# An eight-core Mamba, FFN and attention kernel: first tile in halves of 256 tokens, single warming products, another order of calls

## The chip, the cores and the metric

The kernel runs on the 8 cores of one Trainium2 chip. Every core gets its inputs and writes its part of the output; no core talks to another during the run. The metric is the time of the slowest core in microseconds of device time. A core has a matrix engine (TensorE, PE in the profile, with its weight loads as PEld), VectorE (DVE), ScalarE (ACT), GpSimd (POOL) and SyncE (SP), which here only starts transfers. Each engine runs its own list of instructions in order and waits on semaphores for the others.

## The reference, cut to what matters

The input is 2 sequences of 1024 tokens of width 128. Two layers of a Mamba block come first, then a feed-forward layer with ternary weights, a layer of attention with an exponential decay, and a layer of 16 experts of which 4 are chosen for each token. The Mamba block is where the change lies in its core:

```python
zxbcdt = u @ in_w.T
z, xBC, dt = jnp.split(zxbcdt, [D_INNER, D_INNER + CONV_DIM], axis=-1)
dt = jax.nn.softplus(dt + dt_bias)
xBC = conv_general_dilated(xBC, conv_w, ..., [(D_CONV - 1, 0)], feature_group_count=CONV_DIM)   # 4 taps, causal
xBC = jax.nn.silu(xBC + conv_b)
xh, Bm, Cm = jnp.split(xBC, [D_INNER, D_INNER + D_STATE], axis=-1)
state = dA_t * state + (dt_t * x_t) * B_t;  y_t = state @ C_t      # over the tokens
y = (y + Dp * xh) * jax.nn.silu(z)
y = y * rsqrt(mean(y * y) + EPS) * rms_w
return y @ out_w.T                                                  # added to the layer's input
```

D_INNER is 256 (4 heads of 64), D_STATE 64, CONV_DIM 384, so xBC has 384 channels: x0 and x1 (128 each) and B with C (64 and 64).

## The kernel before, in words

Each core computes the Mamba layers, the feed-forward layer and the keys of all 1024 tokens of its sequence, and the attention's output and the experts for 256 tokens of its own. The Mamba part is cut into tiles n of 512 tokens (0 and 1 are layer 0, 2 and 3 layer 1) and each tile into 4 chunks of 128 tokens; chunks are numbered g = 0 to 15 over both layers.

For a tile, VectorE and ScalarE normalise the input (`stats`, `rstd`, `normed`), TensorE turns it (`turn_in`), ScalarE applies scale and bias (`affine`) and gives u. TensorE then projects: `project_dt` (time steps), `project_x(n, i)` with i = 0 for x1, 1 for B and C, 2 for x0 (lines 545 to 553), and `project_z(n, i)` for the gate (line 564), which writes the two PSUM banks that projections 0 and 1 have used and so waits until all taps of that part are done (`conv_step[i]`). ScalarE's `leave` (line 1116) takes a projection out of PSUM with the newest tap's weight and the bias, and VectorE's `convolution(n, i, k)` (line 1556) adds the other three taps k = 0, 1, 2, each on 512 tokens. Three silu calls on ScalarE (`silu_x0`, `silu_x1`, `silu_bc`, lines 1147 to 1169) give x, B and C, each counted in `silu_step`; `scaled_x` gives D times x, counted in `xsd_ready`; `silu_z` the gate.

The time steps go through `softplus_in`, `softplus` and `softplus_out`; GpSimd's `steps(g)` spreads them over a matrix, TensorE's `differences(g)` (line 572) sums them, ScalarE's `between(g)` takes the exponential L, `sums(n)` and `decays(n)` give the decays of a chunk. A chunk itself is, on TensorE, `chunk_front(g)` (line 578: the product of B and C and turns of x and B; the first of a tile waits for that tile's silu calls), then on VectorE `chunk_front(g)` (line 1570: gm, xdt, btok), on GpSimd `masked(g)` and `decayed(g)`, on TensorE `chunk_back(g)` (line 591), on VectorE `chunk_back(g)` (line 1579), and then `turn_y`, `take_y`, `project_out` and `residual` with `squares` and `gated_rstd` for the norm. GpSimd's `fade` multiplies the state by the chunk's decay, and the states link the chunks of a layer in a row. The statistics of tile 2 need the residuals of chunks 0 to 3, those of tile 3 the residuals of 4 to 7.

The feed-forward layer works on two tiles of 512 tokens: `ffn_turn`, `ffn_high`, `ffn_low`, `ffn_up`, `gelu`, `hidden_squares`, `ffn_down`, `ffn_sums`, `ffn_out`. The attention makes key weights for 6 blocks of earlier tokens (`keys`, `key_weights`, `clip_weights`) and sums the values with them (`gather`), works 8 blocks of the core's own tokens (`own_block`, `own_decay`, `own_now`, `own_past`, `clip_own`, `weigh_values`, `scan_own`, `join_own`), puts the two together (`past`, `past_sums`, `past_values`, `own_inverse`, `gate_own`, `out_own`) and projects (`att_out`). The experts come last.

ScalarE's functions come from table sets; `tables(name)` loads one (line 1172). `stay_warm` (line 772) is a product of two constants, 128 by 128, into a bank that nobody reads: it only keeps TensorE at work. With its second argument it waits for `L_ready`, the count of exponentials.

There is no scheduler at run time. Each engine's list is written out as calls one after another: GpSimd's from line 417, TensorE's from line 814, ScalarE's from line 1298, VectorE's from line 1958. The order of these calls, and the waits inside them, set the order of all the work.

## Time and profile before

| | us |
|---|---|
| median of 3 runs (lowest, highest) | 201.01 (200.73, 203.94) |
| the profiled execution | 202.43 |
| its span on the slowest core, core 6 | 200.6 |
| spans of the other cores | 198.0 to 199.5 |
| granted TensorE clock, mean over the span | 0.988 on core 6, 0.994 to 1.000 on the others |
| busy on core 6: PE, DVE, ACT, POOL | 186.5, 155.6, 128.7, 90.4 |

The span runs from the first to the last instruction of a core; the time of an execution has some more around it. The granted clock is a share of TensorE's full clock of 2.4 GHz: a share of 0.5 is 1.2 GHz. Every view but the list of cores is of one core, and the first line of the groups below says which.

### The profile page before, as it was taken

The page shows a single profiled execution, that of the slowest core. Times are in us where ns is not written, and L with a number is a line of the kernel's source. Part 1 is how long each engine was busy: PE and PEld are TensorE (multiplying, and loading weights), DVE is VectorE, ACT ScalarE, POOL GpSimd, SP SyncE. Part 2 cuts the span into 40 slices and gives each one's busy share as a digit, 9 for nine tenths or more (in the row PEclk, how much of TensorE's full clock was granted, in tenths as well). Part 3 has the DMA queues.
Part 4 walks back from the last instruction along what each step waited for, and adds up shares of the span by engine and source line. Part 5 has one row for each costly group of instructions (what it writes and reads, how often), then busy time and mean ns, then how long its engine had stood idle before and what let it go on. Part 6 is the DMA issues. An engine that isn't in the chain of part 4 may idle for free.

```text
span 200.6 us, 3525 instructions; the slowest of 8 cores (198.0 to 200.6 us)
## 1 busy us (share of the span) xinstructions
PE 186.5 (93%) x1116; PEld 146.9 (73%) x1116; DVE 155.6 (78%) x445; ACT 128.7 (64%) x308; POOL 90.4 (45%) x124
## 2 busy tenths in 40 slices
PE   7799999999999999999899999999999899678990
PEld 3556868867678886776699765878777699577880
DVE  3478589868799679985888986537769989985983
ACT  2257987986659948888663556925468359924440
POOL 4045577465679647739489400870015323400000
PEclk9969999999999999999999999999999999999998
DMA  5799990000000000000000000000000000000000
GB/s 85 188 261 292 233 340 29 0 3 2 0 0 3 2 0 3 2 0 0 0 5 0 0 0 3 0 0 0 5 2 0 0 3 0 0 0 3 0 0 26
DMA packets 3704, 7.47 MB, mean 37 GB/s; under 512 B 1507, under 2 KB 1763, under 8 KB 3559
## 3 DMA queue, kind: packets, MB, share of 16 engines
q1 hardware_dynamic: 3687, 7.26, 13.4%
q8 instruction: 9, 0.15, 0.3%
q14 instruction: 8, 0.07, 0.1%
HBM read 7.12 MB, written 0.13 MB: 36 GB/s over the span
## 4 chain that ended last, share of the span: by engine, by line
PE 68%; DVE 15%; ACT 9%; DMA 3%; issue 3%; SPq 1%; DVEq 0%; ACTq 0%
PE p_y L608 5%; PE p_diff L576 5%; PE turn L553 5%; PE turn L731 4%; PE p_ds L613 3%; PE p_out L632 3%; DMA x<-in_x 3%; PE p_y L601 2%; ACT L1172 2%; PE turn L569 2%; PE turn L718 2%; PE p_gt L586 2%; PE p_ds L809 2%; DVE w L1802 2%; PE p_gt L676 2%
## 5 line engine op out<-in xcount | busy, mean ns | idle before, releaser
L1567 DVE SCALAR_TENSOR_TENSOR acc<-turn,par,acc 128x511 f32<-128x511 f32 (+2 forms) x36 | 26.2, 744 | 3.7 <-ACT acc L1125 3.3
L311 POOL TENSOR_TENSOR st<-a,cst 128x512 f32<-128x512 f32 x16 | 17.5, 1102 | 17.2 <-DVE a L1552 11.0
L336 POOL TENSOR_TENSOR mt<-gm,L 128x512 f32<-128x512 f32 x16 | 20.4, 1273 | 10.0 <-DVE gm L1575 6.0
L397 POOL TENSOR_TENSOR w<-run,w 128x512 f32<-128x512 f32 x8 | 10.6, 1327 | 30.0 <-DVE run L1796 30.0
L1172 ACT ACT_TABLE_LOAD x16 | 20.5, 1283 | 0.3
L576 PE MATMUL p_diff<-st,cst 128*128 128x512 f32 x32 | 16.6, 602 | 0.1
L608 PE MATMUL p_y<-xdt,mt 128*128 128x64 f32 x128 | 16.1, 268 | 0.0
L608 PEld LDWEIGHTS p_y<-xdt,mt 128*128 128x128 f32 x128 | 15.6, 192 | 0.0
L553 PE MATMUL turn<-u,win 128*128 128x512 f32 x24 | 13.7, 665 | 0.4 <-DVE raw L1540 0.4
L345 POOL TENSOR_TENSOR xdec<-xdt,decay 128x256 f32<-128x256 f32 x16 | 10.2, 642 | 6.8 <-DVE btok L1577 6.8
L1138 ACT ACTIVATE L<-p_diff 128x512 f32<-128x512 f32 x16 | 9.5, 591 | 4.1 <-PE p_diff L576 3.9
L632 PE MATMUL p_out<-wout,yT 128*128 128x128 f32 x64 | 10.8, 291 | 0.5 <-ACT yT L1194 0.2
L632 PEld LDWEIGHTS p_out<-wout,yT 128*128 128x128 f32 x64 | 8.5, 190 | 3.6 <-ACT yT L1194 2.9
L355 POOL TENSOR_TENSOR faded<-state,decay 128x256 f32<-128x256 f32 x14 | 9.0, 645 | 4.4 <-DVE state L1599 4.4
L378 POOL TENSOR_TENSOR hsq<-hid 128x512 f32<-128x512 f32 x4 | 4.1, 1040 | 14.8 <-ACT hid L1219 14.8
L1796 DVE TENSOR_TENSOR_SCAN run<-keep,w 128x514 f32<-128x514 f32 x8 | 10.4, 1302 | 0.1
L613 PE MATMUL p_ds<-xdec,btok 128*128 128x256 f32 x32 | 10.4, 407 | 0.0
L1252 ACT ACTIVATE ew<-turn 128x512 f32<-128x512 f32 x9 | 5.4, 596 | 7.5 <-PE turn L719 5.7
L731 PE MATMUL turn<-vt,ew 128*128 128x129 f32 x72 | 9.8, 275 | 0.0
L1125 ACT ACTIVATE acc<-turn,par 128x512 f32<-128x512 f32 x12 | 9.2, 773 | 0.8 <-PE turn L553 0.8
L731 PEld LDWEIGHTS turn<-vt,ew 128*128 128x128 f32 x72 | 9.3, 192 | 0.5 <-DVE ew L1739 0.2
L1194 ACT ACTIVATE yT<-p_out 128x256 f32<-128x256 f32 x16 | 6.0, 378 | 5.3 <-PE p_out L622 5.1
(291 smaller groups left out, 535.5 us busy)
## 6 DMA issues: line engine op xcount, KB each, us to landing
watt<-in_watt SPq DMA_DIRECT2D x1, 1536.0 KB
win<-in_win SPq DMA_DIRECT2D x2, 322.0 KB, 4.9
x<-in_x SPq DMA_DIRECT2D x2, 256.0 KB, 4.4
wvn<-in_wvn SPq DMA_DIRECT2D x1, 512.0 KB
wo<-in_wo SPq DMA_DIRECT2D x1, 512.0 KB
gproj<-in_gproj SPq DMA_DIRECT2D x1, 512.0 KB
uproj<-in_uproj SPq DMA_DIRECT2D x1, 512.0 KB
dproj<-in_dproj SPq DMA_DIRECT2D x1, 512.0 KB
```

What stands on the lines that cost most here:

```text
L311: v.tensor_tensor(st[g % 2][:, :, :], a[n % 2][:, c, :].unsqueeze(2).broadcast_to([P, NH, Q]), tri.unsqueeze(1).broadcast_to([P, NH, Q]), ...
L336: v.tensor_tensor(mt[g % 2][:, :, :], gm[g % 2][:, :].unsqueeze(1).broadcast_to([P, NH, Q]), L[g % 2][:, :, :], ALU.mult).then_inc(mt_read ...
L397: v.tensor_tensor(w4[f_][:, 2:, 1:], run[f_][:, :, 0:OWN], w4[f_][:, 2:, 1:], ALU.add).then_inc(ab_ready, 1)
L553: mm(turns[XBANK[i]][:, :], win[:, n // NT, lo:lo + P], u[:, :], start=True, stop=True).then_inc(x_full[i], 1)
L576: mm(p_diff[:, :, :], low, st[g % 2][:, :, :], start=True, stop=True).then_inc(diff_full, 1)
L608: last = mm(p_y[:, 0, h, :], mt[b][:, h, :], xdt[b][:, h, :], start=False, stop=True, skip_group_check=True)
L613: mm(p_ds, btok[b][:, :], xdec[b][:, :, :], start=True, stop=True).then_inc(ds_full, 1)
L632: last = mm(p_o, yT[g % 2][:, i, :], wout[:, g // NK, i, :], start=(i == 0), stop=(i == 1))
L731: last = mm(m_at(f_), ew[i % 2][:, f_ * P:(f_ + 1) * P], vt[:, i, :], start=(i == 0 and f_ % FPB == 0), stop=(i == NPREV - 1), skip_group_ ...
L1172: act.preload_act_table_set(name + "_and_others")
L1567: v.scalar_tensor_tensor(acc[:, j, late:], turns[XBANK[i]][:, 0:TT - late], par[:, l, w:w + 1], acc[:, j, late:], ALU.mult, ALU.add).then_ ...
L1796: v.tensor_tensor_scan(flat(run[f_]), flat(keep), w4[f_][:, 0:2, :].rearrange("p a t -> p (a t)"), 0.0, ALU.mult, ALU.add)\
```

## The change: what it does

Four things change.

1. For tile 0 only, `convolution`, `silu_x0`, `silu_x1`, `silu_bc` and `scaled_x` are called in halves of 256 tokens, and their counters go up by 6 and 4 in place of 3 and 2. `chunk_front(0)` waits for the three first halves, `chunk_front(2)` for all six calls, and `chunk_back` in the same manner for the scaled copies. `project_z(0, i)` and `sums(0)` wait for both halves of their part.
2. Of the 14 warming products up to `chunk_front(0)` 8 are left. Later ones are moved, added and left out: 10 before and 10 after on bank p_diff up to the gathers, none of them now among the gathers.
3. The calls of all four engines' lists stand in another order.
4. The helpers `taps_done`, `scaled_done` and `span` say the new counts.

The core of the diff, with a cut of the lists:

```diff
+def taps_done(n):
+    return 3 * (n + 1) + (3 if n >= 0 else 0)
+def scaled_done(n):
+    return 2 * (n + 1) + (2 if n >= 0 else 0)
+def span(half):
+    return slice(0, TT) if half is None else slice(half * TT // 2, (half + 1) * TT // 2)
...
             def sums(n):
-                at(pe, conv_step[2], 3 * (n + 1))
+                at(pe, conv_step[2], taps_done(n))
...
             def project_z(n, i):
-                at(pe, conv_step[i], 3 * (n + 1))
+                at(pe, conv_step[i], taps_done(n))
...
             def chunk_front(g):      # TensorE
                 if c == 0:
-                    pe.wait_ge(silu_step, 3 * (n + 1))
+                    pe.wait_ge(silu_step, taps_done(n) if n else 3)
+                if g == NC // 2:
+                    pe.wait_ge(silu_step, taps_done(0))
...
             def chunk_back(g):       # TensorE
                 if c == 0:
-                    pe.wait_ge(xsd_ready, 2 * (n + 1))
+                    pe.wait_ge(xsd_ready, scaled_done(n) if n else 2)
+                if g == NC // 2:
+                    pe.wait_ge(xsd_ready, scaled_done(0))
...
-            def silu_x1(n):
-                at(act, conv_step[0], 3 * n + 3)
+            def silu_x1(n, half=None):
+                q = span(half)
+                at(act, conv_step[0], 3 if half == 0 else taps_done(n))
                 at(act, y_full, NC * (n - 1))
-                f(xs[n % 2][:, 1, :], acc[:, 1, :], ACT.Silu).then_inc(silu_step, 1)
+                f(xs[n % 2][:, 1, q], acc[:, 1, q], ACT.Silu).then_inc(silu_step, 1)
...
-            def convolution(n, i, k):
+            def convolution(n, i, k, half=None):
-                l, j = n // NT, PARTS[i][1]
+                l, j, q = n // NT, PARTS[i][1], span(half)
                 if k:
-                    dve.wait_ge(conv_step[i], 3 * n + k)
+                    dve.wait_ge(conv_step[i], taps_done(n) - 3 + k if half != 0 else k)
...
-                v.scalar_tensor_tensor(acc[:, j, late:], turns[XBANK[i]][:, 0:TT - late], par[:, l, w:w + 1], acc[:, j, late:],
+                to = slice(max(late, q.start), q.stop)
+                v.scalar_tensor_tensor(acc[:, j, to], turns[XBANK[i]][:, to.start - late:to.stop - late], par[:, l, w:w + 1], acc[:, j, to],
                                        ALU.mult, ALU.add).then_inc(conv_step[i], 1)
```

The four lists, as they are after the change, in the stretches that the prediction speaks of ("w" is `stay_warm`; names shortened where plain):

```text
TensorE, opening:  turn_in(0) w w w w project_dt(0) w project_x(0,2) project_x(0,0) w project_x(0,1) differences(0) w
                   differences(1) sums(0) w turn_in(1) differences(2) project_z(0,0) chunk_front(0) project_z(0,1)
                   chunk_front(1) chunk_back(0) chunk_front(2) project_x(1,0) project_dt(1) turn_y(0) chunk_back(1) ...
  before:          ... project_dt(0) w project_x(0,2) w w w project_x(0,1) project_x(0,0) differences(0) w sums(0)
                   differences(1) w turn_in(1) w differences(2) w project_z(0,0) project_z(0,1) w w chunk_front(0)
                   project_dt(1) chunk_front(1) project_x(1,2) chunk_back(0) chunk_front(2) ...
VectorE, opening:  taps (part, k, half): 2,0,0  2,1,0  0,0,0  2,2,0  2,0,1  2,1,1  0,1,0  2,2,1  0,2,0  0,0,1  1,0,0
                   0,1,1  1,1,0  0,2,1  1,2,0  1,0,1  1,1,1  1,2,1, then chunk_front(0) chunk_front(1) magnitudes
  before:          taps (part, k): 2,0 2,1 2,2 1,0 0,0 0,1 0,2 1,1 1,2, then magnitudes chunk_front(0) softplus_in(1) ...
ScalarE, opening:  leave(0,2) leave(0,0) leave(0,1) between(0) between(1) decays(0) tables(silu) silu_x1(0,0)
                   silu_x0(0,0) silu_bc(0,0) silu_x1(0,1) scaled_x(0,0,0) silu_bc(0,1) scaled_x(0,1,0) affine(1)
                   silu_x0(0,1) silu_z(0,0) silu_z(0,1) tables(natural_log_exp) ...
  before:          leave(0,2) leave(0,1) leave(0,0) between(0) decays(0) between(1) tables(silu) silu_x0(0)
                   silu_x1(0) silu_bc(0) affine(1) silu_z(0,0) silu_z(0,1) scaled_x(0,0) scaled_x(0,1) ...
TensorE, tile 2:   ... project_out(2) chunk_front(5) differences(5) chunk_back(4) turn_y(3) chunk_front(6) project_out(3)
                   differences(6) turn_y(4) chunk_back(5) turn_in(2) differences(7) project_out(4) project_dt(2)
                   chunk_front(7) project_x(2,2) project_x(2,0) turn_y(5) chunk_back(6) project_x(2,1) ...
VectorE, tile 2:   chunk_back(3) chunk_front(5) residual(2) chunk_back(4) residual(3) stats(2) normed(2) chunk_front(6) ...
  before:          chunk_back(3) residual(2) chunk_front(4) chunk_front(5) residual(3) stats(2) normed(2) chunk_front(6)
                   chunk_back(4) ...
GpSimd, chunk 6:   masked(6) gated_wout(1) fade(6) steps(8) decayed(6) add_input(0) decayed(7)
  before:          decayed(5) decayed(6) steps(7) ... masked(6) steps(8) fade(6)
TensorE, FFN 0:    chunk_front(14) chunk_back(12) differences(15) chunk_front(15) w ffn_turn(0) chunk_back(13) ffn_up(0,0) ...
  before:          chunk_front(14) differences(14) chunk_back(12) ffn_turn(0) differences(15) ffn_up(0,0) chunk_front(15)
                   ffn_up(0,1) chunk_back(13) ...
ScalarE, FFN 0:    ffn_scales(0) between(14) age_rows between(15) ffn_high(0)       (before: age_rows ahead of x2_rstd(0))
VectorE, FFN 0:    ffn_stats(0) ffn_norm(0) chunk_front(14) chunk_back(12) ffn_low(0) ternary(1) chunk_back(13)
                   chunk_front(15)                                                  (before: chunk_front(15) after hidden_sum(0))
TensorE, own:      ... own_decay(5) gather(4,0) own_block(6) gather(4,1) gather(5,0) gather(5,1) own_decay(6) own_block(7)
                   own_decay(7)
  before:          ... own_decay(5) own_block(6) gather(4,0) own_decay(6) gather(4,1) own_block(7) gather(5,0)
                   gather(5,1) own_decay(7)
VectorE, tail:     scan_own(5) past clip_own(6) weigh_values(6) scan_own(6) clip_own(7) weigh_values(7) scan_own(7)
                   past_values gate_own(0) out_own(0) gate_own(1) gate_own(2) out_own(1) gate_own(3) out_own(2)
                   out_own(3) gate_own(4) gate_own(5) out_own(4) gate_own(6) out_own(5) out_own(6) gate_own(7) out_own(7)
ScalarE, tail:     own_now(7) tables(natural_log_exp) own_past(7) own_inverse(0) past_sums own_inverse(1) ...
  before:          own_now(7) tables(natural_log_exp) own_past(7) past_sums own_inverse(0) own_inverse(1) ...
```

## Rows read from the trace of the kernel before

**Rows 1.** The page: busy us, share of the span, instructions; chain by engine.
```profile
PE 186.5 (93%) x1116; PEld 146.9 (73%) x1116; DVE 155.6 (78%) x445; ACT 128.7 (64%) x308; POOL 90.4 (45%) x124
...
PE 68%; DVE 15%; ACT 9%; DMA 3%; issue 3%; SPq 1%; DVEq 0%; ACTq 0%
```

**Rows 2.** The list of cores, two of eight: span in us, granted clock.
```profile
core 0: 199.5 us, clock 0.999
...
core 6: 200.6 us, clock 0.988
```

**Rows 3.** Windows, core 4, then core 6: busy us (instructions) by engine, clock, DMA.
```profile
22.40:95.00 72.60, 71.96 (x431) 55.08 (x429) 61.05 (x189) 57.50 (x139) 48.14 (x62) 1.00 0.11 33
...
115.00:125.00 10.00, 9.38 (x43) 5.79 (x43) 7.36 (x28) 6.47 (x20) 0.00 (x0) 1.00 0.01 2
...
170.00:180.00 10.00, 7.21 (x58) 6.48 (x57) 9.51 (x20) 6.54 (x17) 2.73 (x2) 1.00 0.00 0
```

**Rows 4.** Timeline, TensorE, core 4, opening: start us, us, line, tiles, idle.
```profile
17.26 1.89 PE L569 MATMUL turn<-win,u 128*128 128x256 f32 x8
18.99 0.61 PE L776 MATMUL p_out<-cst 128*128 128x128 f32 x4
19.70 0.49 PE L586 MATMUL p_gt<-ct,bt 128*128 128x128 f32 x2
```

**Rows 5.** Timeline, ScalarE, core 4, opening.
```profile
16.04 1.28 ACT L1172 ACT_TABLE_LOAD   x1
17.34 0.63 ACT L1169 ACTIVATE xs<-acc 128x512 f32<-128x512 f32 x1
...
19.02 0.63 ACT L1164 ACTIVATE ct<-acc 64x512 f32<-64x512 f32 x1
```

**Rows 6.** Timeline, VectorE, core 4, opening.
```profile
11.22 6.63 DVE L1567 SCALAR_TENSOR_TENSOR acc<-turn,par,acc 128x511 f32<-128x511 f32 x9 [0.23 <-ACT acc L1125]
```

**Rows 7.** Groups with shapes apart, core 6: busy us, mean ns of one, idle.
```profile
L1567 DVE SCALAR_TENSOR_TENSOR acc<-turn,par,acc 128x511 f32<-128x511 f32 x12 | 8.9, 746 | 3.4 <-ACT acc L1125 3.3
L1617 DVE SCALAR_TENSOR_TENSOR h<-p_out,r,x 128x128 f32<-128x128 f32 x8 | 2.8, 345 | 0.9 <-PE p_out L632 0.8
...
L1187 ACT ACTIVATE junk<-yg 128x256 f32<-128x256 f32 x16 | 6.6, 410 | 0.5 <-DVE yg L1591 0.3 <-DVE yg L1607 0.2
...
L1169 ACT ACTIVATE xs<-acc 128x512 f32<-128x512 f32 x4 | 2.5, 630 | 0.0
```

**Rows 8.** Timeline, TensorE, core 6, first gathers.
```profile
134.70 0.38 PE L776 MATMUL p_diff<-cst 128*128 128x128 f32 x2
134.92 1.06 PE L731 MATMUL turn<-vt,ew 128*128 128x129 f32 x8
```

**Rows 9.** Timeline, TensorE, core 6, own blocks and last gathers.
```profile
157.00 0.70 PE L745 MATMUL p_out<-own_mix,watt 128*128 128x256 f32 x2 [0.64 <-DVE w L1787]
...
166.33 0.61 PE L731 MATMUL p_diff<-vt,ew 128*128 128x129 f32 x4
```

**Rows 10.** Timeline, ScalarE and VectorE, core 6, tail.
```profile
165.68 1.28 ACT L1172 ACT_TABLE_LOAD   x1
...
169.92 0.49 ACT L1276 ACTIVATE w<-w,twice 128x256 f32<-128x256 f32 x1
...
176.38 0.42 ACT L1278 ACTIVATE w<-w 128x256 f32<-128x256 f32 x1
...
166.97 0.56 DVE L1765 TENSOR_TENSOR prod<-turn,wvn 128x384 f32<-128x384 f32 x1 [0.17 <-PE p_diff L731]
...
178.79 0.86 DVE L1809 SCALAR_TENSOR_TENSOR w<-w,prev 128x256 f32<-128x256 f32 x2
```

**Rows 11.** Timeline, core 6: residual(3) on VectorE, chunk_front(8) on TensorE.
```profile
45.04 0.34 DVE L1617 SCALAR_TENSOR_TENSOR h<-p_out,r,x 128x128 f32<-128x128 f32 x1
...
65.67 0.39 PE L586 MATMUL p_gt<-ct,bt 128*128 128x128 f32 x2
```

**Rows 12.** Timeline, TensorE: project_x(0,1) and (0,0), core 0, then core 6.
```profile
12.36 1.88 PE L553 MATMUL turn<-u,win 128*128 128x512 f32 x4
...
12.24 3.18 PE L553 MATMUL turn<-u,win 128*128 128x512 f32 x4
```

More of the change, by code:

```diff
@@ L838, in _ @@
             project_z(0, 1)
-            stay_warm(p_out)
-            stay_warm(p_out)
-            chunk_front(0)
-            project_dt(1)
             chunk_front(1)
-            project_x(1, 2)
             chunk_back(0)
             chunk_front(2)
+            project_x(1, 0)
+            project_dt(1)
+            turn_y(0)
+            chunk_back(1)
+            project_x(1, 2)
+            project_out(0)
+            differences(3)
             project_x(1, 1)
-            turn_y(0)
-            project_x(1, 0)
@@ L850, in _ @@
-            chunk_back(1)
-            differences(3)
+            chunk_front(3)
+            turn_y(1)
+            differences(4)
             sums(1)
-            project_out(0)
-            chunk_front(3)
+            project_out(1)
             chunk_back(2)
-            turn_y(1)
             project_z(1, 0)
-            project_out(1)
             project_z(1, 1)
+            chunk_front(4)
+            turn_y(2)
             chunk_back(3)
-            turn_y(2)
-            chunk_front(4)
@@ L863, in _ @@
             project_out(2)
-            differences(4)
+            chunk_front(5)
+            differences(5)
+            chunk_back(4)
             turn_y(3)
-            chunk_front(5)
+            chunk_front(6)
             project_out(3)
-            differences(5)
-            chunk_front(6)
-            chunk_back(4)
+            differences(6)
+            turn_y(4)
+            chunk_back(5)
             turn_in(2)
-            differences(6)
+            differences(7)
+            project_out(4)
@@ L873, in _ @@
             project_dt(2)
-            project_x(2, 1)
-            turn_y(4)
-            project_x(2, 2)
-            chunk_back(5)
-            project_x(2, 0)
-            differences(7)
-            chunk_front(7)
-            chunk_back(6)
+            chunk_front(7)
+            project_x(2, 2)
+            project_x(2, 0)
+            turn_y(5)
+            chunk_back(6)
+            project_x(2, 1)
+            project_out(5)
+            sums(2)
+            turn_y(6)
             differences(8)
-            project_out(4)
@@ L884, in _ @@
[L884 removed]
             chunk_back(7)
[L886 removed]
+            differences(9)
+            project_out(6)
+            mean_weight(1)
             project_z(2, 0)
[L888 to L889 removed]
+            chunk_front(8)
+            turn_y(7)
             project_z(2, 1)
[L891 to L894 removed]
             chunk_front(9)
[L896 removed]
             chunk_back(8)
@@ L905, in _ @@
             chunk_front(11)
+            project_x(3, 0)
             project_x(3, 1)
             project_dt(3)
-            project_x(3, 0)
             differences(11)
+            turn_y(9)
             chunk_back(10)
-            turn_y(9)
+            project_out(9)
             project_x(3, 2)
-            project_out(9)
-            chunk_back(11)
+            differences(12)
             project_z(3, 0)
@@ L917, in _ @@
             project_z(3, 1)
+            chunk_back(11)
             project_out(10)
-            differences(12)
             sums(3)
@@ L1418, in _ @@
             between(14)
+            age_rows()
+            between(15)
             ffn_high(0)
-            between(15)
+            squares(12)
             tables("gelu")
-            squares(12)
             gelu(0, 0)
+            take_y(12)
             gelu(0, 1)
@@ L1429, in _ @@
             gated_rstd(12)
-            take_y(12)
+            hidden_root(0)
             take_y(13)
-            hidden_root(0)
+            squares(14)
             gated_rstd(13)
-            age_rows()
+            take_y(14)
             x2_rstd(0)
-            take_y(14)
-            squares(14)
             gated_rstd(14)
```

420 lines of the change are left out of this document (212 added, 208 removed).

## The prediction

> **What bounds the kernel now.** Read first the page's busy lines and its chain of waits [rows 1]: TensorE is busy 93% of the span and holds 68% of the chain. Then the spans by core [rows 2]: seven cores lie between 198.0 and 199.5 us, core 6 at 200.6, the only one whose granted clock fell early on. The profiled execution took 202.43 us, so 1.8 us lie around its longest span; the median of the runs shown is 201.01, which with the same 1.8 is a longest span of 199.2, that of core 0. So the profile is a run with core 6's mishap in it, the median one without; I make the sum as a difference, set it against both, and read the opening on core 4, which ran undisturbed.
>
> Then the stages by window [rows 3]. From 22.4 to 95 us TensorE is busy 71.96 of 72.60 us: the order written by hand keeps it full, and a change of that order can win 0.64 us there and a few waits too short for a row, no more. From 115 to 125 it has gaps and warming products, and from 170 to 180 it is busy 7.21 of 10.00 us while VectorE and ScalarE set the end.
>
> Last the opening. TensorE ends tile 0's gate projection, fills 0.7 us with warming products, and starts chunk_front(0) at 19.70 [rows 4]. It waits for ScalarE's last silu, 19.02 + 0.63; before that come the table load at 16.04 and three silu calls from 17.34, on whole tiles [rows 5]. VectorE's nine taps take 11.22 to 17.85 [rows 6].
>
> **The change part by part.** *Halved taps.* No row has a tap of 256 elements. The form costs 746 ns at 511 elements and 345 at 128 [rows 7], 1.05 ns an element, so 0.48 us at 256 (bounds: 0.37, half a whole one, and 0.75). Calls without a wait between start about 0.08 us before the former ends, calls on their own result 0.03 after: 0.40 and 0.51 us. Fourteen and four of them make 7.6 us where nine took 6.63, so the last half tap ends at 18.8. But the fifteenth, which completes the first half of B and C, ends at 17.4, and x0's last half tap at 14.7.
> The Trainium skill, "VectorE: DVE Perf Modes", section "The TRN2 errata — SBUF-src ops pay a fixed extra latency per instruction", speaks against halving: keep tiles at 512 elements or more. By its PSUM row a half tap would be an estimated 0.39 us, eighteen 7.1. The trace agrees on the fixed part [rows 7]; by either price the fifteenth tap is not the last wait.
>
> *Halved silu.* ScalarE: exponent(0) and, because sums(0) now waits for all taps of x0 (14.7), exponent(1) at 15.1 and the decays at 15.6, then the table at 15.7 to 17.0. A Square of 256 takes 0.41 us against 0.63 for a silu of 512 [rows 7]; start to start I take 0.31 for a half of x, 0.37 for each of B and C. So x1 17.0, x0 17.3, B 17.6, C 18.0 to 18.36. TensorE meanwhile does sums, turn_in(1), differences(2) and project_z(0,0), until 18.0, and waits. **chunk_front(0) starts at 18.4 in place of 19.7: 1.3 us.**
>
> *What that costs.* project_z(0,1), half of the 1.89 in [rows 4], 0.87 start to start, was done in the idle time and is now behind chunk_front(0): it covers part of VectorE's 0.8 us for gm, xdt and btok, but project_dt(1) covered that before. chunk_front(1) then waits 0.2 for btok. Left: 1.3 - 0.87 - 0.2 = 0.2 to 0.4; I take **-0.3** (bounds -1.3, nothing lost, and +0.6, half taps at 0.75 us: the fifteenth then ends near 22, but a price so near a whole one goes against both rows of [rows 7]). The six warming products left out (0.22 each) lie in waits and free nothing by themselves; their cover is the clock (rivals). magnitudes, 1.27 us, moves behind two fronts and is hidden by TensorE's cb0 and cf2.
>
> *Middle, 22.4 to 95 us.* The products are the same, TensorE is full. I went through the new order call by call up to chunk_back(12). Waits go (0.3 before project_out(2), and for differences(12), chunk_front(14)) and others come: sums(1) for x0's taps 0.25, project_out(2) for take_y(2) behind the table load 0.35, differences(13) for exponent(12) 0.75, chunk_front(15) for VectorE's front(14), which now stands behind ffn_norm, 0.75. On GpSimd decayed(6) now stands behind steps(8), which waits for softplus_out(2); it comes out 0.4 us before chunk_back(6) asks for it. Added at the rows' face, with no short waits, the walk ends 1.9 us early; but more waits come than go, so most of that is short waits which my walk leaves out and the trace contains. I take **-0.2**, bounds -1.6 and +2.7 (rivals).
>
> *FFN of tile 0 and its border.* chunk_back(13) moves ahead of ffn_up(0,0) and fills its wait for xf_lo; a warming product that waits for the last exponent is new, 0.22, and exponent(15) now stands behind age_rows, 1.04 us on ScalarE, with ffn_high behind it; ready near 93.7 on core 4, where TensorE is there at 94.1. Seven warming products become ten, in waits for residual(13) to (15). The chain over GpSimd (squares, ffn_input, masked(15)) keeps its order. **-0.2**, bounds -0.9 and +0.7.
>
> *Gathers.* Two warming products between the first gathers go where TensorE is never idle [rows 8]: 134.70 to 134.92 is 0.22 each, **-0.4** (bounds 0, -0.7 with the third, which hid a gelu).
>
> *Own blocks and tail.* own_block(5) waited 0.64 at 157.00 for weigh_values(3) [rows 9]. Now gather(5,0) and (5,1) stand ahead of own_decay(6) and own_block(7): the gathers end 166.8 - 1.3 - 0.2 = 165.3, and past(), 1.7 us at 166.97, starts there. In exchange own_now(7) is last: tanh ends at 167.4, the table (1.28 at 165.68) at 168.7, own_past(7) at 169.1, own_inverse(0) at 170.0, the eight sums at 172.3, and seven inverses of 0.85 (169.92 to 176.80 is eight) at 178.3. Gate and output of block 7: 0.9. End 179.2, where VectorE ended at 178.79 + 0.86 = 179.65 [rows 10]: -0.45; with most of the 0.64 given back earlier, **-0.9** (bounds -1.6 and +0.5, if ScalarE, now the bound, gets its start no earlier). Routing and experts: their swaps lie beside 32 last products; nothing.
>
> **Sum**: -0.3 - 0.2 - 0.2 - 0.4 - 0.9 = -2.0 us. Against the profiled 202.43, with core 6 as it was, 200.4; against the median 201.01, **199.0 us**.
>
> **Rivals.** (a) *Face value*: the middle really closes up, -1.6 instead of -0.2, the rest as above: 197.6, and with half of the opening's bound besides 197.0. For it: calls were moved to where their inputs are ready by my walk. Against it: [rows 3], 0.64 us idle.
> (b) *Tile 2's chain becomes the bound; slower.* Before, residual(3) starts at 45.04 and chunk_front(8) at 65.67 [rows 11], 20.6 us, through statistics, projection, taps and silu. The new order puts front(5), back(4) and front(6) ahead of residual(3), and it starts 2.7 us later. My walk has the chain in 17.5 us, because TensorE has done more of chunk work by then. It decides at about 18 us: if the chain needs its 20.6 again, chunk_front(8) starts up to 2.7 late, time 199.0 + 2.7 = 201.7, slower than before. Against it: half the chain's length is TensorE's other work, not latency.
> (c) *Clock.* On core 6 the two projections project_x(0,1) and (0,0) took 3.18 us, on core 0 1.88 [rows 12]: at 1.2 in place of 2.4 GHz, after a stretch in which TensorE had little to do; with the warming products between, 1.7 us. The change leaves six out there. A stretch of that length on the slowest core: 199.0 + 1.7 = 200.7. Against it: both projections now follow at once, and the work is as dense. The Trainium skill, "TensorE: Matmul & The Clock Gate", section "What's actually happening", has the clock fall after idleness, and the rows agree in direction.
> (d) *Nothing in front*: half taps or half silus near the upper bound, the opening gives 0 and the tail half: 200.2.
>
> **Numbers.** Forecast 0.45, (a) 0.20, (b) 0.10, (c) 0.10, (d) 0.15. Faster or slower by over 2% (4.0 us, about what a measurement of this kernel tells from no change) is below 197.0 or above 205.0. Below 197.0 lie half of (a), when the opening or the tail reaches its bound as well, 0.10, and a tenth of the forecast, 0.05: together 0.15. Above 205.0: (b) and (c) together with a bad order elsewhere, 0.03. Range 196.8 to 201.9: it takes in (a) and (b).
>
> **What would show it.** chunk_front(0) 1.0 to 1.4 us earlier on an undisturbed core; half taps near 0.48 us; project_z(0,1) behind it; chunk_back(12) ending at most 1 us earlier; residual(3) some 2 us later, chunk_front(8) not later; past() earlier by 1.5 to 2 us and own_inverse(7) later than before relative to own_decay(7). I am wrong if TensorE shows waits over 0.5 us before chunk_front(8), if several cores show 1.2 GHz before 25 us, or if chunk_back(12) comes over 1.5 us earlier.

## The result, and the profile after

The changed kernel takes **223.52 us** (median; 223.03 to 223.95) against 201.39 us of the kernel before in the same comparison: ratio 1.109, 95% interval 1.098 to 1.119. The kernel is 11% slower, far outside my range of 196.8 to 201.9. A ratio leaves out executions in which only one die (cores 0 to 3 or 4 to 7) is slowed down, and here that is the effect itself, so for the experiments the number of executions with a slowed core stands beside it.

The page of the changed kernel's slowest core: busy time by engine, the granted clock in 40 slices of the span (tenths), the chain of waits by engine.

```profile
PE 210.3 (95%) x1104; PEld 167.9 (76%) x1104; DVE 157.5 (71%) x454; ACT 130.1 (59%) x314; POOL 89.6 (40%) x124
...
PEclk9998888888888888888887688876888999998898
...
PE 87%; DVE 5%; ACT 4%; DMA 1%; issue 1%; DVEq 0%; ACTq 0%
```

TensorE is busy 24 us longer than before with 12 product instructions fewer, and holds 87% of the chain instead of 68% [rows 1]. The clock row says why: from the fourth slice to the thirty-first it reads 8 or less, not 9. The list of cores:

```profile
core 0: 197.9 us, clock 0.995
...
core 2: 201.0 us, clock 0.981
...
core 4: 221.0 us, clock 0.850
core 5: 220.8 us, clock 0.850
core 6: 219.8 us, clock 0.855
core 7: 221.2 us, clock 0.845
```

Core 0 is as fast as the best core before (198.0 us); four cores are 23 us slower. Windows of core 4, with the granted clock before the last two columns:

```profile
0.00:14.00 14.00, 11.64 (x38) 6.11 (x39) 7.37 (x34) 6.00 (x15) 4.37 (x16) 1.00 0.70 172
14.00:30.00 16.00, 15.52 (x81) 12.11 (x80) 11.67 (x33) 12.92 (x30) 8.57 (x15) 0.82 0.96 291
30.00:115.00 85.00, 85.00 (x436) 66.98 (x435) 65.04 (x193) 58.97 (x138) 49.19 (x60) 0.81 0.01 2
115.00:179.00 64.00, 62.80 (x324) 50.66 (x324) 41.68 (x104) 31.26 (x76) 22.27 (x30) 0.81 0.00 1
179.00:187.00 8.00, 7.87 (x58) 7.15 (x58) 7.13 (x16) 4.04 (x9) 2.64 (x2) 1.00 0.01 2
```

Full clock up to 14 us, then **0.81 of it**, neither of the two levels of 1.2 and 2.4 GHz, for most of what follows; from 179 us on it is back at 1.00. Cut finer, the fall of this core lies between 14 and 15 us and the return between 172 and 174. In 85 us core 4 issues 436 products where core 0 of the same execution issues 521. One kind of product in that window, core 0, then core 4 (count, busy, mean ns):

```profile
L589 PE MATMUL p_diff<-st,cst 128*128 128x512 f32 x24 | 12.6, 605 | 0.3 <-ACT L L1149 0.3
...
L589 PE MATMUL p_diff<-st,cst 128*128 128x512 f32 x26 | 16.0, 704 | 0.0
```

That is 16% a product, and no instruction was added to it. In all six executions recorded, some cores lie at a mean clock of 0.84 to 0.86 and spans of 218.6 to 221.9, always in the pairs 0-1, 2-3, 4-5 or 6-7: two cores in one of them, four to eight in the others.

The 0.81 is not all that such a core loses. On core 7 two stretches show half clock inside it, though TensorE is busy throughout:

```profile
120.00:124.00 4.00, 4.00 (x23) 4.00 (x24) 0.84 (x2) 1.52 (x7) 2.71 (x4) 0.56 0.00 0
148.00:152.00 4.00, 4.00 (x19) 3.51 (x17) 2.78 (x15) 0.76 (x3) 0.00 (x1) 0.55 0.00 0
```

Core 0 reads 1.00 over all of 100 to 175 us. So the 22 us are the price of the 0.81 level and of what comes with it; no run parts the two. The Trainium skill, "TensorE: Matmul & The Clock Gate", section "Seeing it yourself", tells of a third state at 13/16 of the full clock, a limit on peak current that takes a whole die once three of its cores run dense products, and that operands of all ones do not trip. The level agrees (0.81); the extent does not: in one of the six executions cores 2 and 3 fall (0.844 and 0.850) while cores 0 and 1 of their die read 0.980 and 0.995, and the measurement decides.

What the change is worth without the fall can be read on core 0. Its opening, TensorE (start us, us, line, tiles):

```profile
16.50 1.02 PE L589 MATMUL p_diff<-st,cst 128*128 128x512 f32 x2
17.36 1.03 PE L582 MATMUL turn<-win,u 128*128 128x256 f32 x4
18.71 0.49 PE L601 MATMUL p_gt<-ct,bt 128*128 128x128 f32 x2 [0.33 <-ACT ct L1177]
...
19.36 1.03 PE L582 MATMUL turn<-win,u 128*128 128x256 f32 x4
```

ScalarE and VectorE there:

```profile
15.91 1.28 ACT L1186 ACT_TABLE_LOAD   x1
17.20 0.42 ACT L1162 ACTIVATE xs<-acc 128x256 f32<-128x256 f32 x1
...
18.24 0.41 ACT L1177 ACTIVATE ct<-acc 64x256 f32<-64x256 f32 x1
...
11.28 7.63 DVE L1587 SCALAR_TENSOR_TENSOR acc<-turn,par,acc 128x255 f32<-128x255 f32 x18 [0.52 <-ACT acc L1136]
```

The first chunk starts at 18.71 where core 4 of before had 19.70 [rows 4]. Against that core, chunk_front(4) is 1.2 us early (36.9 for 38.1), chunk_front(8) 0.5 late (63.5 for 63.0), the last chunk_back 0.8 late, own_block(0) 0.8 late (142.7 for 141.9), and the span ends at 197.85 for 197.97. At full clock the whole change is worth **0.1 us**, not 2.0.

Two cores can be set side by side like this only if they start alike. The first product of project_x(0, 2) starts at 9.24 us on this core 0 and at 9.19 on core 4 of before, but over the cores of all traces here it mostly starts somewhere between 8.9 and 10.8 us, and a core that starts later ends later. Below, "from its own start" means from that product. From it, the seven undisturbed cores of before reach chunk_front(0) after 10.5 us and their end after 188.8 (all within 0.1); core 0 of the changed kernel after 9.5 and 188.7. So 0.1 us it is, by this reading too.

### The profile page after: what moved, and what is told of

It is laid out like the page before. It is cut to its first block, busy times and chain, and to the rows that moved or that the text cites. A ratio compares the mean times of both kernels' runs of the same rounds, so it can differ in the third digit from the quotient of the medians.

```text
span 221.0 us, 3517 instructions; the slowest of 8 cores (197.9 to 221.2 us)
## 1 busy us (share of the span) xinstructions
PE 209.6 (95%) x1104; PEld 166.6 (75%) x1104; DVE 157.5 (71%) x454; ACT 130.1 (59%) x314; POOL 89.7 (41%) x124
## 4 chain that ended last, share of the span: by engine, by line
PE 84%; DVE 6%; ACT 4%; DMA 3%; issue 1%; SPq 1%; POOL 0%; DVEq 0%; POOLq 0%
PE p_diff L589 8%; PE p_y L625 7%; PE turn L735 4%; PE turn L748 4%; PE p_ds L630 4%; PE turn L566 4%; PE p_out L649 4%; PE turn L582 4%; PE p_y L618 3%; DMA x<-in_x 3%; PE p_gt L601 2%; PE p_diff L793 2%; PE p_gt L693 2%; PE p_out L639 2%; PE turn L693 2%; PE turn L811 2%
## 5 line engine op out<-in xcount | busy, mean ns | idle before, releaser
L1587 DVE SCALAR_TENSOR_TENSOR acc<-turn,par,acc 128x256 f32<-128x256 f32 (+6 forms) x45 | 27.2, 636 | 3.2 <-ACT acc L1136 2.6
L324 POOL TENSOR_TENSOR st<-a,cst 128x512 f32<-128x512 f32 x16 | 16.5, 1041 | 18.0 <-DVE a L1571 14.7
L589 PE MATMUL p_diff<-st,cst 128*128 128x512 f32 x32 | 19.7, 703 | 0.5 <-ACT L L1149 0.5
L625 PE MATMUL p_y<-xdt,mt 128*128 128x64 f32 x128 | 18.9, 299 | 0.0
L625 PEld LDWEIGHTS p_y<-xdt,mt 128*128 128x128 f32 x128 | 18.6, 223 | 0.0
L649 PEld LDWEIGHTS p_out<-wout,yT 128*128 128x128 f32 x64 | 10.6, 222 | 3.8 <-issue 2.4
L630 PE MATMUL p_ds<-xdec,btok 128*128 128x256 f32 x32 | 12.3, 471 | 0.0
L735 PE MATMUL turn<-watt,mix_k 128*128 128x512 f32 x18 | 11.4, 719 | 0.5 <-ACT ew L1266 0.5
L748 PE MATMUL turn<-vt,ew 128*128 128x129 f32 x72 | 11.6, 309 | 0.0
L748 PEld LDWEIGHTS turn<-vt,ew 128*128 128x128 f32 x72 | 11.1, 225 | 0.6 <-DVE ew L1759 0.3
L1816 DVE TENSOR_TENSOR_SCAN run<-keep,w 128x514 f32<-128x514 f32 x8 | 10.5, 1310 | 0.2
```

The source lines that it names most:

```text
L324: v.tensor_tensor(st[g % 2][:, :, :], a[n % 2][:, c, :].unsqueeze(2).broadcast_to([P, NH, Q]), tri.unsqueeze(1).broadcast_to([P, NH, Q]), ...
L589: mm(p_diff[:, :, :], low, st[g % 2][:, :, :], start=True, stop=True).then_inc(diff_full, 1)
L625: last = mm(p_y[:, 0, h, :], mt[b][:, h, :], xdt[b][:, h, :], start=False, stop=True, skip_group_check=True)
L630: mm(p_ds, btok[b][:, :], xdec[b][:, :, :], start=True, stop=True).then_inc(ds_full, 1)
L649: last = mm(p_o, yT[g % 2][:, i, :], wout[:, g // NK, i, :], start=(i == 0), stop=(i == 1))
L735: mm(p_keys[i][h], mix_k[:, k], watt[:, 0, n], start=True, stop=False)
```

## Experiments

**1. Which part brings the clock down.** Four kernels on one chip (chip 6). The changed kernel again:

> The changed kernel once more, unchanged. In its profile one die's cores show a granted clock of 0.81 from about 14 to 173 us (spans 220 to 221 us) and the other die's cores full clock (197.9 to 201.0). Theory P (the program causes it): every execution has at least one pair of cores at a mean clock near 0.85, time 222 to 224 us. Rival S (a passing state of the chip, met by chance): at least one execution in three comes out near 200 us, and runs of the kernel before on the same chip show it as well.

202.5, 203.7, 222.7 and 224.1 us: cores at 0.81 in 2 of 4 executions, where all six of the first comparison had some (its chip is not on record). The kernel before showed such a core in 1 of 7 there. Theory P missed, since not every execution fell, and both signs of rival S, chance, are there; what speaks against chance is the run after next.

The changed kernel with the six warming products of the opening put back:

```
 project_x(0, 2)
+stay_warm(p_out) x2
 ...
 turn_in(1)
+stay_warm(p_out)
 differences(2)
+stay_warm(p_out)
 project_z(0, 0)
+stay_warm(p_out) x2
 chunk_front(0)
```

> The changed kernel with the six warming products put back on TensorE between project_x(0,2) and chunk_front(0) (two after project_x(0,2), one after turn_in(1), one after differences(2), two after project_z(0,0)). Theory W (the clock of 0.81 follows from what TensorE does in the opening, with fewer light products between the heavy ones): the low clock is gone or rarer, time 199 to 202 us. Rival O (it follows from the order or the halves, whatever the warming products do): 222 to 224 us as before.

204.71 us, ratio 1.0166 [1.0125, 1.0207], 0.81 in none of 4. The 20 us are gone, 3 are left. Four executions beside two falls in four are few; the later runs with these products back add to them.

The kernel before without the same six, and nothing else changed:

```
 project_x(0, 2)
-stay_warm(p_out) x2
 ...
 turn_in(1)
-stay_warm(p_out)
 differences(2)
-stay_warm(p_out)
 ...
 project_z(0, 1)
-stay_warm(p_out) x2
 chunk_front(0)
```

> The kernel before with only six warming products left out, at the places where the change leaves them out. Theory W: clock 0.81 on some cores, 222 us or more. Rival O: 200 to 202 us, as before, since those six products lay in waits; at most 1.7 us more where a core falls to 1.2 GHz for a stretch.

223.51 us, 0.81 in 6 of 6 executions. The list of its cores:

```profile
core 0: 197.8 us, clock 0.997
...
core 4: 220.8 us, clock 0.851
core 5: 221.2 us, clock 0.855
core 6: 220.7 us, clock 0.856
core 7: 219.6 us, clock 0.860
```

Six products of 0.22 us left out of the kernel before, and nothing else, do the whole damage of the change: 6 of 6 beside 1 of 7 on the same chip. With them back the changed kernel, order and halves and all, showed no 0.81 in 4. So the order of calls and the halves are not needed for it; whether they make it rarer (2 of 4) is not shown.

The halves alone, in the kernel before's order on TensorE and GpSimd:

```
-convolution(0, 2, 0) ...    (9 whole taps, 4 silus, 2 scaled copies)
+convolution(0, 2, 0, 0) ... (18, 8 and 4 halves, in the change's order)
```

> The kernel before with tile 0's taps, silu calls and scaled copies in halves, in the changed kernel's order of these calls on VectorE and ScalarE; TensorE's and GpSimd's lists and all warming products as before. Theory H (the halves bring on the low clock, by starting all engines' work closer together): 222 us or more. Rivals W and O: the clock stays at 1.0 and the time within 0.7 us of the kernel before: chunk_front(0) about 0.6 to 1.3 us earlier, because project_z(0,1) now waits for the last half tap at 18.8 us and stands ahead of it.

206.63 us, ratio 1.0283 [1.0237, 1.0328], 0.81 in none of 4. Theory H missed, and so did the time that the rivals gave, no more than 0.7 us from the kernel before. TensorE, core 6:

```profile
16.06 0.84 PE L574 MATMUL turn<-a,cst 128*128 128x16 f32 x6 [2.45 <-DVE acc L1596]
...
24.08 1.05 PE L556 MATMUL turn<-win,u 128*128 128x4 f32 x8 [1.47 <-ACT u L1126]
...
26.12 1.92 PE L567 MATMUL turn<-u,win 128*128 128x512 f32 x2
```

sums(0) waits 2.45 us for the last half tap of x0, which in the change's order comes late; chunk_front(0) starts at 21.9; and after the waits every core has a stretch at half clock (the pair of products at 26.12 takes 1.92 us, where such a pair takes 1.02 at 30.25, at full clock). Halves in TensorE's old order cost 5 us.

**2. The three microseconds left.** In the run with the six put back, core 6 by windows:

```profile
175.00:181.00 6.00, 4.21 (x29) 3.46 (x29) 4.56 (x15) 2.35 (x7) 0.00 (x0) 1.00 0.00 0
181.00:187.00 6.00, 6.00 (x27) 5.16 (x28) 2.73 (x15) 2.63 (x5) 0.00 (x0) 0.72 0.01 3
```

and TensorE there:

```profile
178.97 0.39 PE L793 MATMUL turn<-cst 128*128 128x128 f32 x2
180.95 0.65 PE L798 MATMUL p_out<-cst,x 128*128 128x128 f32 x2 [1.59 <-DVE x L1961]
...
183.31 1.06 PE L811 MATMUL turn<-x3T,gproj 128*128 128x256 f32 x2
...
186.47 0.60 PE L811 MATMUL turn<-x3T,gproj 128*128 128x256 f32 x2
```

With one warming product instead of five ahead of route_in() TensorE idles 1.59 us, and then the experts' products take 1.06 a pair, at 1.2 GHz, in place of 0.60. The same stretch holds up cores 1 to 3 of the changed kernel (200.5 to 201.0 us); from their own start they end 1.7 to 3.0 us after core 0. The edit, with the six back in the opening and the warming products among the experts where they stood before:

```
 att_out(7)
-stay_warm(turns[1])
+stay_warm(turns[1]) x5
 route_in()
```

> The changed kernel with the six warming products back in the opening, and TensorE's list from att_out(7) on as in the kernel before (five warming products ahead of route_in() instead of one, and those among the experts where they stood). Theory A, the thinned warming ahead of the routing costs the rest: the stretch at half clock near 181 us that six of eight cores showed with the six products alone is gone, every core lies between 198 and 199.5 us, and the time falls from 204.7 to 201 to 202 us, level with the kernel before. Theory B, the half clock there comes from the new order of the chain ahead of it (att_start, att_out): the stretch stays and the time stays at 204 to 205 us. On both, no core shows a clock of 0.81.

202.41 us, 1.0048 [1.0019, 1.0076], 0.81 in none of 6: theory A, a little short. No core shows half clock at 181. From their own start the seven clean cores end after 189.3 to 189.6 us, 0.8 later than core 0 of the changed kernel, and they reach chunk_front(0) after 10.3 us for 9.5: in this order the six cost 0.8 us.

With tile 0 whole:

```
-return 3 * (n + 1) + (3 if n >= 0 else 0)
+return 3 * (n + 1)
 ... (taps, silus and copies of tile 0 whole, in the order of before)
```

> As the run with the six warming products and the old end of TensorE's list, but tile 0's taps, silus and scaled copies whole, in the kernel before's order of VectorE and ScalarE up to there; all later lists are those of the change. If the halves are worth what the opening shows (the first chunk about 1.0 us earlier without the six products, 0.1 us with them, and nothing of it left by chunk 8), this run lies within 0.5 us of the run with halves: 201 to 202 us. The rival, that the halves carry the opening: it is 1 us or more slower than the run with halves.

203.43 us, 1.0087 [1.0056, 1.0118]. The first product of project_x(0, 2) and the first of chunk_front(0), with halves (core 3) and with whole tiles (core 5):

```profile
9.49 1.12 PE L567 MATMUL turn<-u,win 128*128 128x512 f32 x2
...
19.76 0.39 PE L602 MATMUL p_gt<-ct,bt 128*128 128x128 f32 x2
...
9.05 1.12 PE L567 MATMUL turn<-u,win 128*128 128x512 f32 x2
...
19.73 0.49 PE L602 MATMUL p_gt<-ct,bt 128*128 128x128 f32 x2 [0.29 <-ACT ct L1189]
```

The first chunk starts at the same time on both, but the second core began 0.44 us earlier: from its own start 10.27 us with halves, 10.68 with whole tiles, and the same on every other clean core of the two traces. The ends agree, 189.3 to 189.6 us with halves and 189.9 to 190.1 without. So with the six products in place the halves, with the order of calls that goes with them, are worth 0.4 us in front and 0.5 at the end. The medians differ by 1.0 us, but their intervals overlap.

**3. The tail alone.**

```
 (TensorE's, ScalarE's and VectorE's lists as before up to the first own block, then the change's)
 gather(5, 1)
+own_decay(6)
+own_block(7)
 own_decay(7)
 ... five stay_warm ahead of route_in() stay
```

> The kernel before up to the first own block, and the change's order of TensorE, ScalarE and VectorE from there on, with the five warming products ahead of route_in() kept. On clean cores the stretch from own_block(0) to att_out(7) took 35.3 us before and 34.3 us in the changed kernel, and from there to the end 20.8 us in both once the warming stays. Theory A, the change's order of the tail is worth its 1.0 us by itself: the cleanest cores end near 197.0 instead of 197.9, and the time is 200.3 to 200.7 us, 0.995 to 0.997 of the kernel before. Theory B, the tail only catches up what the middle left late: no gain, ratio 1.000. My prediction had put 0.9 us on this part.

200.25 us, **0.9968** [0.9943, 0.9994], 0.81 in none of 11: theory A. By the medians it gains some 0.6 us, and from their own start all eight cores of the trace end after 187.9 to 188.0 us where before had 188.8, 0.8 earlier. It is the one kernel here that is faster than before, by 0.3%.

**4. Which of the six, and what in them.** Subsets of the six left out of the kernel before, two on chip 3:

```
 project_x(0, 2)
-stay_warm(p_out) x2          (the early two out)

-stay_warm(p_out) x4          (the late four out: behind turn_in(1),
                               differences(2), project_z(0, 1) twice)
```

> The kernel before without the two warming products behind project_x(0, 2) alone; the other four of the six stay. Theory A, what brings the 0.81 clock is that the four projections of x follow one another with almost no light product between them, ahead of 13 us: pairs of cores at 0.81 in some executions and about 223 us. Theory B, it is the density between 15 and 19 us: no 0.81, 201 to 202 us. Theory C, every light product counts a little: the low clock comes in some executions and not in others.

> The kernel before without the four warming products behind turn_in(1), differences(2) and project_z(0, 1); the two behind project_x(0, 2) stay. The mirror of the run without the early two. The low clock began at 13.9 to 14.7 us in the changed kernel, before any of these four would have run, so theory A (the early two decide) expects 201 to 202 us and no 0.81 here; theory B (the late four decide) 222 to 224 us; theory C (every light product counts) some executions of each kind.

201.10 us (1.0002 [0.9975, 1.0030]) and 201.06 us (1.0013 [0.9977, 1.0050]), 0.81 in none of 10 each. By itself this says that any of them is enough on that chip. Then three on chip 14: all six moved ahead of project_x(0, 2); the early two and the last two out; and the changed kernel with only the early two put back, and the five ahead of route_in().

```
+stay_warm(p_out) x6          (moved)
 project_x(0, 2)
```

> The kernel before with the six warming products moved: all of them run ahead of project_x(0, 2), none of the six between the heavy products that follow. The number of products is that of the kernel before. Theory A, what counts is how tightly the heavy products stand behind one another between 9 and 19 us: the clock of 0.81 comes as in the run without the six, in most executions, 220 to 224 us. Theory B, what counts is how long TensorE has been in use ahead of them, or the count: no 0.81, and about 1.3 us lost in front, 202 to 203 us.

> The kernel before without four of the six: the two behind project_x(0, 2) and the two behind project_z(0, 1) are out, those behind turn_in(1) and differences(2) stay. The early two alone and the late four alone could each be left out without the low clock. Theory A, any two of the six are enough: 200.5 to 201.5 us, no 0.81. Theory B, the two early ones or the pair behind project_z(0, 1) must be there, one of them at least: 0.81 on pairs of cores and 220 us or more.

> The changed kernel with only the two warming products behind project_x(0, 2) back, and TensorE's list from att_out(7) on as before. If two are enough in the change's order too, this keeps the half us or so that the other four cost in front (the first chunk near 19.2 us instead of 19.8) and the tail without the half clock: clean cores at 198.2 to 198.6, the time 201 to 201.8 us, no 0.81. Rival: in the change's order, which has one more light product taken away between the projections, two are not enough, and some executions show the 0.81 clock and 220 us or more.

Six moved: median 202.19 us, 0.81 in 2 of 11. Theory A had most executions fall and theory B none: both missed. With the six ahead of them the heavy products stand as closely as without the six. Two stay: 0.81 in **7 of 10**, median 223.30. Changed kernel with the early two: 201.88 us, 1.0036 [1.0010, 1.0062], 0.81 in **none of 11**, the first chunk 9.9 us from its own start. The kernel before there: 2 of 31.

Then the products themselves: the six in their places, with the layer's weights in place of a matrix of ones times the identity.

```
+def dense_warm(bank):
+    mm(bank[:, 0:P], win[:, 0, 0:P], win[:, 0, P:2 * P], start=True, stop=True)
 project_x(0, 2)
-stay_warm(p_out) x2
+dense_warm(p_out) x2
 ... (and the other four)
```

> The kernel before with the six warming products in their places, of the same shape and number, but on other operands: 128 columns of the layer's own projection weights times 128 others, in place of a matrix of ones times the identity. Nothing else differs, and the time of each product is the same 0.22 us. Theory A, the six work as cover because they part the heavy products in time: as the kernel before, 201 to 202 us, 0.81 in no execution or one. Theory B, they work because ones times the identity is light work for TensorE while real numbers are not: the clock of 0.81 returns on pairs of cores in most executions, 220 to 224 us.

> The kernel before without the two warming products behind project_x(0, 2) and without those behind turn_in(1) and differences(2); the pair behind project_z(0, 1) stays. With the middle two alone staying, seven of ten executions fell to 0.81; with the first two alone staying, none of ten. If the cover must come early, before the clock falls at 14 to 15 us, this pair, at 19 us, helps least of all: 0.81 in most executions, 220 us or more. If any pair helps by its count, as the middle pair: some executions of each kind. If the pair between the gate projection and the first chunk is the one that counts: no 0.81 and 201 to 202 us.

Dense operands: 223.89 us, 0.81 in **6 of 6** executions, beside 0 of 7 of the kernel before on the same chip (7). Its opening on core 2, which stayed at full clock, TensorE:

```profile
10.04 1.13 PE L554 MATMUL turn<-u,win 128*128 128x512 f32 x2
11.00 0.61 PE L780 MATMUL p_out<-win 128*128 128x128 f32 x4
11.45 0.39 PE L777 MATMUL p_out<-cst 128*128 128x128 f32 x2
11.67 1.88 PE L554 MATMUL turn<-u,win 128*128 128x512 f32 x4
```

and core 4, which did not, by windows:

```profile
9.00:14.00 5.00, 5.00 (x21) 2.89 (x21) 4.33 (x17) 3.36 (x11) 2.04 (x2) 0.98 0.91 231
14.00:19.00 5.00, 5.00 (x25) 3.74 (x24) 4.89 (x9) 3.55 (x7) 3.67 (x5) 0.81 1.01 307
```

The dense products (L780) stand where the light ones stood and take the same time; the heavy products are as far apart as before; and the clock falls at 14 us. So neither the spacing nor the number of products is enough as cover: **it depends on their operands**. I call ones times the identity light work; what about these operands counts, no run tells. Only the last two staying: 222.95 us, 7 of 7.

**5. A difference of chips.** The early two out had given 0 of 10 on chip 3; the same program with the pair at 19 us out as well, 7 of 10 on chip 14, though the clock falls at 14 us, ahead of that pair. So four subsets ran once more, side by side, on chip 5:

> The kernel before without the two warming products behind project_x(0, 2), once more, beside the other subsets on one chip. Up to 19 us it is the same program as the one that leaves out the pair behind project_z(0, 1) as well, in which the clock fell at 14.4 us in seven of ten executions, on another chip. If only the work ahead of the fall matters, the two must fall alike on one chip: 0.81 here in about as many executions as there. If the pair at 19 us matters too, none here.

> The kernel before without the four late ones, once more, beside the other subsets on one chip. If the two behind project_x(0, 2), the only ones of the six ahead of the fall at 14 us, are what counts, no 0.81 and 201 us, whatever the chip. If its ten clean executions belonged to the chip, 0.81 in most.

> The kernel before without all six, once more, as the other end of the scale on this chip: 0.81 in all or nearly all executions, 223 us, on any chip. If it stays clean here, the chips differ and the counts of different calls can't be compared.

> The kernel before without the pair behind project_x(0, 2) and the pair behind project_z(0, 1), once more, on the same chip as the run without the first pair alone. Seven of ten before. Its count beside that of the first pair alone says whether the pair at 19 us has a part: alike, it has none; this one clearly more often, it has.

On this chip nothing falls by the program: 201.08, 201.77, 201.09 and 201.46 us, ratios 1.0007, 1.0022, 1.0005 and 1.0001, all intervals with 1 in them; 0.81 in 1, 0, **0** and 1 of 10, the kernel before 1 of 31. The two falls have 228.3 and 225.8 us and cores down to a mean clock of 0.81 and 0.83, like three of the five falls of the kernel before (0.81 to 0.82, 226.8 to 229.1 us); the kernels that fell in most executions read 0.84 to 0.87 and 222 to 225 us. The very kernel that fell in 6 of 6 executions on chip 6 is as fast as the kernel before on chip 5. No chip was used at two times, so the chip and the hour can't be told apart. The counts, by chip (executions with a core below a mean clock of 0.9):

| kernel | chip 6 | chip 3 | chip 14 | chip 7 | chip 5 |
|---|---|---|---|---|---|
| before | 1 of 7 | 1 of 22 | 2 of 31 | 0 of 7 | 1 of 31 |
| six out | 6 of 6 | | | | 0 of 10 |
| early two and last two out | | | 7 of 10 | | 1 of 10 |
| early two and middle two out | | | | 7 of 7 | |
| six on dense operands | | | | 6 of 6 | |
| six moved ahead | | | 2 of 11 | | |
| early two out | | 0 of 10 | | | 1 of 10 |
| late four out | | 0 of 10 | | | 0 of 10 |
| changed | 2 of 4 | | | | |
| changed, six back | 0 of 4 | 0 of 6 | | | |
| changed, early two back | | | 0 of 11 | | |

Only columns can be compared. "Changed, six back" on chip 3 and "changed, early two back" also have the five ahead of route_in(). Not in the table, each without a fall: halves in the order of before (4, chip 6), whole tile 0 (5, chip 3), the tail alone (11, chip 14). On chips 6, 7 and 14 the program decides: there every kernel that keeps the early two on light operands stays up nearly always, and those without them fall in half of the executions (changed) or more, but for the one in which the six run a little earlier (2 of 11). That is what one expects if the work ahead of the fall at 14 us counts. It is argued from different kernels, not shown: neither the early two out alone nor the late four out alone was run on a chip on which a subset falls. Chips 3 and 5 say nothing on the subsets: chip 5 stays up even without all six, and on chip 3 no run without all six was made.

## Why the prediction was wrong

**The step that failed** is one clause: that the six warming products left out "lie in waits and free nothing by themselves; their cover is the clock (rivals)". It failed twice. In time, by 0.8 us: in the order of before the clause holds, and without the six chunk_front(0) still comes 10.5 us from the core's own start; but in the new order they are on the path, 10.3 us with them and 9.5 without. And in the clock, by 22 us: the sum had nothing for it. I had the right place in rival (c), at 0.10, but priced it at 1.7 us, from a stretch at 1.2 GHz on one core [rows 12]. What came was another level, 0.81, on two to eight cores, from 14 us on and for most of the run. I took the warming products for a guard against idleness, saw that the new opening has both projections in a row, and concluded that it needs less guard. The runs show another danger: with these light products left out, or replaced by dense ones of the same shape, the clock falls to 0.81. By what in TensorE's load it is brought down is open; that the heavy products stand too close is not enough, as the run with the six moved ahead fell in 2 of 11 only. No row of before had that level, so no sum from rows gives 22 us; what stood nearest among my signs of being wrong was 1.2 GHz on several cores before 25 us; the cores and the time fit, the level does not.

Point by point, on core 0 of the changed kernel against core 4 of before:
- *Half taps*: 0.48 us estimated, 478 ns measured; 7.6 for all, 7.63 measured. Right. The other estimate given there, 0.39 us, was 0.09 too low.
- *Half silus*: C's first half ends at 18.65, predicted 18.36; the first chunk 1.0 us earlier instead of 1.3. Right in mechanism.
- *Net of the opening*, -0.3, and *middle*, -0.2 with a bound of +2.7: together -0.5 forecast, +0.3 measured at chunk_back(12) (92.1 for 91.8). The two can't be parted at chunk_front(4), which is 1.2 us early: 0.7 of that is the time of the six, which I had said would not come free, and by then TensorE has run 169 product instructions where before had run 195, twelve of the 26 being the six, so the new order has put work behind it. At chunk_front(8), with 328 for 338, it is 0.5 late. Two waits that I had put at 0.75 each came smaller, before differences(13) 0.34 and before chunk_front(15) 0.53. The largest I had not seen:

```profile
81.64 0.59 PE L582 MATMUL turn<-win,u 128*128 128x256 f32 x2
83.00 0.44 PE L639 MATMUL p_out<-cst,yg 128*128 128x128 f32 x2 [0.77 <-DVE s L1637]
...
88.28 1.12 PE L589 MATMUL p_diff<-st,cst 128*128 128x512 f32 x2 [0.34 <-ACT L L1149]
95.63 0.49 PE L601 MATMUL p_gt<-ct,bt 128*128 128x128 f32 x2 [0.53 <-DVE btok L1597]
```

  TensorE is busy 29.73 us of the 31 between 63 and 94 us, 30.56 before. Rival (b) did not come: residual(3) is 3.2 us later (45.52 for 42.35), chunk_front(8) only 0.5.
- *Border* -0.2: from 0.3 late at chunk_back(12) to 0.8 at the last chunk_back and 0.7 at 116 us, so +0.4. Wrong in sign. *Gathers* -0.4: 0.7 late becomes 0.8, so two products fewer gained nothing.
- *Tail* -0.9: 0.8 late at own_block(0) becomes 0.1 early at the end. past() starts at 162.78 for 164.32, own_inverse(7) ends 1.35 later, as predicted. Alone it measured 0.6 us by the medians and 0.8 in the trace. Right.
- *Routing and experts*, "nothing": four warming products fewer ahead of route_in() cost three cores 1.7 to 3.0 us at 1.2 GHz. I had called the swaps free because they lie beside products; the wait of 1.59 us in front did not.

Two slips in the numbers changed nothing: rival (d) as worded gives 199.8 us and not 200.2 (0.3 and half of 0.9 on top of 199.0), and the longest span of 199.2 us is not that of core 0, which is 199.5 [rows 2].

## What to carry to other kernels

A warming product had two uses in these runs: ahead of a wait it kept the clock from falling to half, and among or just ahead of heavy products, with light operands, it kept TensorE out of the 0.81 level. Before taking one out, ask which it is; price it by the clock of all that follows, not by its own 0.22 us. Measure such an edit on more than one chip: the one that cost 22 us on chip 6 cost nothing on chip 5. And when two traces are compared by one core each, take the times from each core's own first product, or a late start hides half a us.

## What the runs showed of the hardware

- A third granted level, 0.81, that comes on pairs of cores 13 to 15 us after the start and holds until 172 to 174 us; 128x512 products take 704 ns for 605. Inside it come stretches at half clock while TensorE is busy (0.56 over 120 to 124 us on core 7).
- It depends on the operands: with six products of 128 columns, same shape, place and time, on weights instead of ones and the identity, it comes in 6 of 6 executions instead of 0 of 7.
- It depends on the chip, or on the hour: the same kernel 6 of 6 on one, 0 of 10 on another.
- The kernel before falls too, in 5 of 98 executions, some on one pair, some on a whole die (in one, four cores at a mean clock of 0.81 and spans of 225.8 to 227.3 us). Whether that is the same mechanism is open.
